# Two experts of a top-k mixture start on half of their tokens, and the rest of the top-k runs between their jobs

## What was changed

The first 16 rounds give each pair's best 128 tokens, and these alone are listed and turned. Experts 0 and 1 begin with eight early jobs, each of which holds the first tile of two batches; then eight late jobs hold their second tiles and the left-over tokens; from expert 2 on jobs are as before. There are still 64 jobs. Round 17 runs while the lists are turned, two more run before the first job, and the other 14 run on VectorE, two inside each of the first seven jobs; after the seventh the second half of the lists is made and turned, and TensorE waits for it in its queue. A round has three operations: the values go straight into the list, and the batch's row is added to 16 or 17 rounds' places at once. In early jobs ScalarE, not VectorE, makes the high part of the tokens.

```diff

+        EARLY_ROUNDS = P // 8
+        RAMP_ROUNDS = 3
+        BOTH = 2
+
+
+        class Job:
+
+            def __init__(self, e, tiles, lefts, opens, closes, piece_of):
+                self.e, self.tiles, self.lefts = e, tiles, lefts
+                self.opens, self.closes, self.piece_of = opens, closes, piece_of
+
+        JOBS = []
+        for e in range(BOTH):
+            for b in range(0, B, 2):
+                JOBS.append(Job(e, ((b, 0), (b + 1, 0)), (), False, False, None))
+        EARLY = len(JOBS)
+        for e in range(NE):
+            for b in range(0, B, 2 if e < BOTH else 1):
+                if e < BOTH:
+                    tiles, lefts = ((b, 1), (b + 1, 1)), (b, b + 1)
+                    prepared = b // 2 if e == BOTH - 1 else None
+                else:
+                    tiles, lefts = ((b, 0), (b, 1)), (b,)
+                    prepared = b - 1 if e < NE - 1 and 1 <= b <= PIECES else None
+                JOBS.append(Job(e, tiles, lefts, b == 0, lefts[-1] == B - 1,
+                                None if prepared is None else (e + 1, prepared)))
+        NJ = len(JOBS)
+        JOBS_TO_END = [1 + max(i for i, job in enumerate(JOBS) if job.e == e) for e in range(NE)]
+
...
+        late_bank = flat["t"][:, 2 * KC * B:]
...
                 def best_eight(r):
-                    done = ROW_STEPS + 5 * r
+                    done = ROW_STEPS + 3 * r
+                    eight = slice(r * 8, r * 8 + 8)
                     if r >= 1:
                         v.wait_ge(N["row_steps"], done)
-                    v.max(best8[:], score[:]).then_inc(N["row_steps"], 1)
+                    v.max(best[:, eight], score[:]).then_inc(N["row_steps"], 1)
                     v.wait_ge(N["row_steps"], done + 1)
-                    v.tensor_scalar(best[:, r * 8:r * 8 + 8], best8[:], 1.0, None, ALU.mult) \
-                        .then_inc(N["row_steps"], 1)
-                    v.max_index(place8[:], best8[:], score[:]).then_inc(N["row_steps"], 1)
-                    v.wait_ge(N["row_steps"], done + 3)
-                    v.tensor_scalar(place[:, r * 8:r * 8 + 8], place8[:], batch_base[:, 0:1], None, ALU.add) \
-                        .then_inc(N["row_steps"], 1)
-                    v.match_replace(score[:], best8[:], score[:], -1.0).then_inc(N["row_steps"], 1)
-
-                for r in range(ROUNDS):
+                    v.max_index(place_int[:, eight], best[:, eight], score[:]).then_inc(N["row_steps"], 1)
+                    v.wait_ge(N["row_steps"], done + 2)
+                    v.match_replace(score[:], best[:, eight], score[:], -1.0).then_inc(N["row_steps"], 1)
+
+                def list_rows(r0, r1):
+                    v.wait_ge(N["row_steps"], ROW_STEPS + 3 * r1)
+                    v.tensor_scalar(place[:, r0 * 8:r1 * 8], place_int[:, r0 * 8:r1 * 8], batch_base[:, 0:1], None,
+                                    ALU.add).then_inc(N["placed"], 1)
+
+                for r in range(EARLY_ROUNDS):
                     best_eight(r)
-                v.wait_ge(N["row_steps"], ROW_STEPS + 5 * ROUNDS)
-                for src, kept in enumerate((best, place)):
-                    v.tensor_scalar(left_lists[:, src, :], expert_hot[:], kept[:, MAIN:MAIN + 1], None, ALU.mult) \
-                        .then_inc(N["left_listed"], 1)
-
+                list_rows(0, EARLY_ROUNDS)
+                best_eight(EARLY_ROUNDS)
                 v.wait_ge(N["lists_turned"], 1)
-                v.tensor_copy(row_col[:].rearrange("p t q -> p (t q)"), flat["rec0"][:, NT * PAIRS:2 * NT * PAIRS]) \
-                    .then_inc(N["lists_ready"], 1)
-                v.tensor_copy(left_row[:], flat["rec0"][0:B, 2 * NT * PAIRS + NE:2 * NT * PAIRS + 2 * NE]) \
-                    .then_inc(N["lists_ready"], 1)
-                v.tensor_copy(gate_col[:].rearrange("p t q -> p (t q)"), flat["rec0"][:, 0:NT * PAIRS]) \
-                    .then_inc(N["lists_ready"], 1)
-                v.tensor_copy(left_gate[:], flat["rec0"][0:B, 2 * NT * PAIRS:2 * NT * PAIRS + NE]) \
-                    .then_inc(N["lists_ready"], 1)
+                v.tensor_copy(row_col[:, 0, :], flat["rec0"][:, PAIRS:2 * PAIRS]).then_inc(N["early_ready"], 1)
+                v.tensor_copy(gate_col[:, 0, :], flat["rec0"][:, 0:PAIRS]).then_inc(N["early_ready"], 1)
                 v.wait_ge(N["spread"], 1)
-                v.tensor_copy(b1_col[:], flat["rec1"][:, 0:NE * HC]).then_inc(N["lists_ready"], 1)
+                v.tensor_copy(b1_col[:], flat["rec1"][:, 0:NE * HC]).then_inc(N["b1_ready"], 1)
+                for r in range(EARLY_ROUNDS + 1, EARLY_ROUNDS + RAMP_ROUNDS):
+                    best_eight(r)
+
+                def late_lists():
+
+                    list_rows(EARLY_ROUNDS, ROUNDS)
+                    v.wait_ge(N["placed"], 2)
+                    for src, kept in enumerate((best, place)):
+                        v.tensor_scalar(left_lists[:, src, :], expert_hot[:], kept[:, MAIN:MAIN + 1], None, ALU.mult) \
+                            .then_inc(N["left_listed"], 1)
+                    v.wait_ge(N["lists_turned"], 2)
+                    v.tensor_copy(row_col[:, 1, :], late_bank[:, PAIRS:2 * PAIRS]).then_inc(N["late_ready"], 1)
+                    v.tensor_copy(left_row[:], late_bank[0:B, 2 * PAIRS + NE:2 * PAIRS + 2 * NE]) \
+                        .then_inc(N["late_ready"], 1)
+                    v.tensor_copy(gate_col[:, 1, :], late_bank[:, 0:PAIRS]).then_inc(N["late_ready"], 1)
+                    v.tensor_copy(left_gate[:], late_bank[0:B, 2 * PAIRS:2 * PAIRS + NE]).then_inc(N["late_ready"], 1)
+
...
                         v.wait_ge(N["up_mm"], (q - 1) * HC)
+                    if q < EARLY:
+                        v.wait_ge(N["tok_hi_done"], q + 1)
+                        v.tensor_tensor(out=tok_lo2[:, slot, :, 0:MAIN].bitcast(F32R), in0=turn_bank,
+                                        in1=tok_hi2[:, slot, :, 0:MAIN], op=ALU.subtract).then_inc(N["tok_ready"], 3)
+                        return
                     v.tensor_copy(tok_hi2[:, slot, :, 0:MAIN].bitcast(F32R), turn_bank).then_inc(N["tok_hi_done"], 1)
                     v.wait_ge(N["left_tok_ready"], e + 1)
-                    v.tensor_copy(tok_hi2[:, slot, :, MAIN:CAP].bitcast(F32R), left_hi[:, e % 2, :, b:b + 1]) \
+                    b, n = job.lefts[0], len(job.lefts)
+                    v.tensor_copy(tok_hi2[:, slot, :, MAIN:MAIN + n].bitcast(F32R), left_hi[:, e % 2, :, b:b + n]) \
                         .then_inc(N["tok_ready"], 1)
-                    v.tensor_copy(tok_lo2[:, slot, :, MAIN:CAP].bitcast(F32R), left_lo[:, e % 2, :, b:b + 1]) \
+                    v.tensor_copy(tok_lo2[:, slot, :, MAIN:MAIN + n].bitcast(F32R), left_lo[:, e % 2, :, b:b + n]) \
                         .then_inc(N["tok_ready"], 1)
                     v.wait_ge(N["tok_hi_done"], q + 1)
                     v.tensor_tensor(out=tok_lo2[:, slot, :, 0:MAIN].bitcast(F32R), in0=turn_bank,
...
+                r = EARLY_ROUNDS + RAMP_ROUNDS
+                for q, job in enumerate(JOBS):
+                    if q + 1 < NJ and q + 1 != EARLY:
                         split_tokens(q + 1)
                     act_rest(q, 0)
                     act_rest(q, 1)
-                    if 1 <= e < NE - 1 and 1 <= b <= PIECES:
-                        n = (e + 1) * PIECES + b
-                        v.wait_ge(N["w_hi_done"], n)
-                        v.tensor_tensor(out=piece(w_lo, e + 1, b - 1).bitcast(F32R), in0=piece(w_raw, e + 1, b - 1, True),
-                                        in1=piece(w_hi, e + 1, b - 1), op=ALU.subtract).then_inc(N["w_lo_done"], 1)
+                    if r < ROUNDS:
+                        best_eight(r)
+                        r += 1
+                    if job.piece_of is not None:
+                        en, i = job.piece_of
+                        v.wait_ge(N["w_hi_done"], en * PIECES + i + 1)
+                        v.tensor_tensor(out=piece(w_lo, en, i).bitcast(F32R), in0=piece(w_raw, en, i, True),
+                                        in1=piece(w_hi, en, i), op=ALU.subtract).then_inc(N["w_lo_done"], 1)
                     act_rest(q, 2)
                     act_rest(q, 3)
-                    act_left_rest(q)
+                    if q >= EARLY:
+                        act_left_rest(q)
+                    if q + 1 == EARLY:
+                        split_tokens(q + 1)
+                    if r < ROUNDS:
+                        best_eight(r)
+                        r += 1
                     if q >= 1:
                         finish(q - 1)
-                finish(PAIRS - 1)
+                    if q == EARLY - 2:
+                        assert r == ROUNDS
+                        late_lists()
+                finish(NJ - 1)
...
-                act.wait_ge(N["lists_ready"], 5)
-
-                for q in range(PAIRS):
-                    e, b = divmod(q, B)
+                act.wait_ge(N["b1_ready"], 1)
+
```

(190 more changed lines are left out.)

3 lines of the change are left out of this document (removed).

## The program it belongs to

```python
capacity = max(1, int(Sz * CAP_FACTOR / E) + 1)          # 1024 * 2 / 8 + 1 = 257
scores = jax.nn.softmax(jnp.einsum('bsd,ed->bse', x, router_w), axis=-1)
scores_t = jnp.swapaxes(scores, 1, 2)
gate_vals, sel_idx = jax.lax.top_k(scores_t, capacity)   # per batch and expert
tokens = x[b_idx, sel_idx]
h = jnp.einsum('becd,edh->bech', tokens, w1) + b1[None, :, None, :]
h = jax.nn.gelu(h, approximate=False)                    # hidden size 1024
y = jnp.einsum('bech,ehd->becd', h, w2) + b2[None, :, None, :]
out = jnp.zeros_like(x).at[b_idx, sel_idx].add(y * gate_vals[..., None])
```

## The kernel as it stood

| | |
|---|---|
| time, median of 3 | 2705.31 us |
| the profiled execution: its time, its span | 2698.76 us, 2697.0 us |
| busy over the span | PE 85%, DVE 72%, ACT 49%, POOL 37% |
| 40 slices of the span, tenths, from slice 24 on: PE | 97600899999999998 |
| the same slices: PEclk | 98755999999999999 |
| DVE, a split of an activation part (L1283) | x256, mean 691 ns |
| DVE, the sum of bias and product (L1301) | x64, mean 692 ns |

### Profiler output for the unedited kernel

One profiled execution on the slowest core, in us unless ns is written; L12 is line 12 of the kernel. 1 busy time (PEld: TensorE's weight loads), 2 busy tenths in 40 slices (PEclk: granted clock), 3 DMA queues, 4 the chain that ended last, 5 costly groups with the idle time before them and its releaser, 6 DMA issues. The chain is left out here.

```text
span 2697.0 us, 53446 instructions
## 1 busy us (share of the span) xinstructions
PE 2300.7 (85%) x18493; PEld 2177.1 (81%) x18493; DVE 1941.7 (72%) x5128; ACT 1322.5 (49%) x3500; POOL 984.7 (37%) x1072
## 2 busy tenths in 40 slices
PE   3599999999999999999999997600899999999998
PEld 2488888888888888888888886500899999999998
DVE  2478888888888788888888887499445545555543
ACT  1345555555565565555555553200455545554543
POOL 2223333343333333333333332120444444444443
PEclk7799999999999999999999998755999999999999
DMA  1012122122221221221221211210223323323222
GB/s 54 18 39 42 39 48 43 39 49 44 46 43 41 44 45 41 51 41 40 50 43 38 48 40 38 68 62 0 44 45 75 76 44 79 72 44 75 46 43 28
DMA packets 346619, 125.60 MB, mean 47 GB/s; under 512 B 280928, under 2 KB 339760, under 8 KB 346224
## 3 DMA queue, kind: packets, MB, share of 16 engines
q1 hardware_dynamic: 321264, 88.48, 14.6%
q0 software_dynamic: 25088, 33.70, 7.7%
HBM read 54.69 MB, written 33.88 MB: 33 GB/s over the span
## 5 line engine op out<-in xcount | busy, mean ns | idle before, releaser
L1539 POOL DMA_INDIRECT out_dram<-ys,row_col x128 | 214.9, 1679 | 394.5 <-DVE ys L1308 374.9
L1069 PE MATMUL gram<-mk,k_diag 128*128 128x96 f32 (+2 forms) x2048 | 262.1, 291 | 49.8 <-DMA k_diag<-k_pair 49.8
L1069 PEld LDWEIGHTS gram<-mk,k_diag 128*128 128x128 f32 x2048 | 255.0, 206 | 57.2 <-DMA k_diag<-k_pair 57.2
L1020 PEld LDWEIGHTS rec_banks<-ap,d_diag 128*128 128x128 f32 x2048 | 233.9, 192 | 75.4 <-issue 75.2
L1420 PE MATMUL bank<-w_hi,act_lo 128*128 128x256 f32 x1024 | 288.2, 281 | 0.0
L1418 PE MATMUL bank<-w_hi,act_hi 128*128 128x256 f32 x1024 | 288.1, 281 | 0.0
L1419 PE MATMUL bank<-w_lo,act_hi 128*128 128x256 f32 x1024 | 288.1, 281 | 0.0
L1020 PE MATMUL rec_banks<-ap,d_diag 128*128 128x96 f32 x2048 | 241.7, 276 | 52.8 <-DVE d_diag L816 52.8
L1283 DVE TENSOR_TENSOR act_lo<-act_full,act_hi 128x512 fp32r<-128x512 f32 x256 | 175.0, 691 | 127.3 <-ACT act_hi L1381 127.1
L960 PE MATMUL rec_banks<-mk,s_diag 128*128 128x96 f32 x2048 | 238.8, 275 | 1.5 <-DVE s_diag L243 1.5
L960 PEld LDWEIGHTS rec_banks<-mk,s_diag 128*128 128x128 f32 x2048 | 234.9, 193 | 1.7 <-issue 1.7
(11 more groups left out here) (250 smaller groups left out, 6733.5 us busy)
## 6 DMA issues: line engine op xcount, KB each, us to landing
k_diag<-k_pair SPq DMA_DIRECT2D x256, 64.0 KB, 2.3
t_diag<-t_pair SPq DMA_DIRECT2D x128, 128.0 KB, 3.6
w_raw<-in_L_ffn_w_dram SPq DMA_DIRECT2D x16, 1024.0 KB
x<-in_L_attn_x_dram SPq DMA_DIRECT2D x64, 128.0 KB
xr<-in_L_attn_x_dram SPq DMA_DIRECT2D x64, 128.0 KB
out_dram<-x SPq DMA_DIRECT2D x64, 128.0 KB
h_rows<-h SPq DMA_DIRECT2D x64, 128.0 KB
tok<-h_rows,row_col POOLq DMA_INDIRECT x128, 2.8
```

The lines of the kernel that those rows point to most:

```text
L1020: ins = pe.matmul(twice(h_, j), d_diag[:, u].rearrange("p g i -> p (g i)"), repeated(moving), start=False, stop=True, skip_group_check=True)
L1069: ins = pe.matmul(window(gram, u, U), k_diag2[:, kc_ % 2, u].rearrange("p g i -> p (g i)"), window(keys, u, U), start=True, stop=True)
L1539: pool.indirect_dma_start(out_rows, bass.IndirectOffsetOnAxis(ap=row_col[:, t, q:q + 1], axis=0), ys[:, q % RING, t, :], None, compute_op= ...
```

## A guess before measuring

Before the first job VectorE's chain of rounds bounds the kernel, behind it TensorE. A stream starting 79 us earlier, less 15 given back, saves 64 us: 2705 - 64 = 2641 us, range 2626 to 2657.

## Timing with the edit

Faster: a run takes 2.6% less time than it did.

The changed kernel takes 2636.96 us (median of 4, 2630.81 to 2640.1) against 2707.78 us beside it (median of 4): a ratio of 0.9743, 95% interval 0.9709 to 0.9776, or 70.8 us less. The forecast was 2641 us, 2626 to 2657.

What follows compares the result with a forecast made beforehand.

Steps and rivals of the forecast that it cites:

- The start of the job stream: Ahead of the first job: seventeen rounds and 0.7 us of listing put the first gather 67 us behind round one, 79 earlier.
- the two rounds that stay between the first gather and the first job: Before the first job: two ramp rounds (7.8 us) hide under the gather, so gather to first up matmul stays 9.0 us.
- TensorE doesn't stop in the early jobs: Early jobs: VectorE needs 12.8 us against TensorE's 12.0, and double buffers hide the lag until the late lists.
- The way to the other side: Early jobs: delayed splits stop TensorE, clock 0.50, eight jobs cost 96 us more, handover 6: 2728 us; slower given 0.04.
- The wait for the late lists: TensorE's queue after the early jobs: VectorE lags 2.6 us in the first job, 0.7 in each next six; wait about 9.
- The late gather: At the handover to late jobs: the gather outlasts the one job that covers it by about 3 us.
- The clock: TensorE's clock, at 0.50 in the idle stretch before, may fall for a moment: 2 us.
- the weights of expert 2: In the job stream: expert 2's weights wait for a down product, costing 1 us.
- Given back: In the job stream: losses set against the 79 us earlier start, 15 us in all.

## Looking back

### Why the prediction was right, and which terms were mis-sized

The main cause: 14 of the 33 top-k rounds moved from ahead of the first job, where TensorE stood idle, into the first seven jobs, where VectorE had gaps and TensorE stays busy. With all 33 rounds put back ahead of the first job and the rest of the change kept, the time from the first MAX8 (the first operation of the search) to the end was 935.0 us against 887.1: the move is worth 47.9 of the 68.0 us that the change takes from that stretch (955.1 us before). It saves 54.3 us at the start of the job stream and costs 6.5 us in the stream.

**The start of the job stream, forecast 79 us earlier: right.** It came 79.0 us earlier, 76.2 us behind the first MAX8 instead of 155.2. Three runs split it up:

- 15.2 us are cheaper rounds. With rounds of three operations alone, all ahead of the jobs, the start was at 140.0 us. Of this 33 x 0.21 = 7 us are the two short copies of a round, and 8 us are what those copies lost to GpSimd (below).
- 9.4 us (140.0 - 130.5) come from the first list: with all rounds ahead, but the list of the best 128 made after 16 rounds, its turn, the gathers and the turn of the tokens run under the later rounds.
- 54.3 us (130.5 - 76.2) are the 14 rounds moved into the jobs, 3.88 us each.

The forecast had the two rounds that stay between the first gather and the first job hide wholly under the gather. They don't quite: ScalarE had the high part of the first tokens at 1820.51 us, VectorE ended its last round at 1821.88 and began the low part at 1822.16, and TensorE waited for that. From the first gather to the first up matmul passed 9.5 us, with 9.0 forecast.

**TensorE doesn't stop in the early jobs: right.** From 1829.4 to 1902.3 us it was busy for all of the 72.9 us at a granted clock of 1.00, beside VectorE's 71.86. The way to the other side, in which the delayed splits stop TensorE in every early job and halve its clock, didn't come; it didn't even in the run that kept the split but had the rounds of five operations, where the wait for the late lists grew only from 9.5 to 12.1 us. No run shows what it is worth that in early jobs ScalarE, not VectorE, makes the high part of the tokens; in the kernel before one such copy took VectorE 0.69 us.

**The wait for the late lists, forecast 9 us: the sum right (9.5), the step behind it mis-sized.** The forecast had VectorE 2.6 us late after the first job and 0.7 us later with each of the next six, from 12.8 us of work per early job. The sums of bias and product, one per job, show where VectorE stands (timeline of the kernel after, then of a run whose rounds in the jobs searched 256 of the 1024 columns, so that VectorE had time to spare):

```profile
1849.29 0.67 DVE L1349 TENSOR_TENSOR y_sum<-bank,b_row 128x512 f32<-128x512 f32 x1
...
1861.36 0.67 DVE L1349 TENSOR_TENSOR y_sum<-bank,b_row 128x512 f32<-128x512 f32 x1
...
1909.61 0.67 DVE L1349 TENSOR_TENSOR y_sum<-bank,b_row 128x512 f32<-128x512 f32 x1
```

```profile
1841.13 0.69 DVE L1349 TENSOR_TENSOR y_sum<-bank,b_row 128x512 f32<-128x512 f32 x1 [2.50 <-PE bank L1499]
...
1900.60 0.69 DVE L1349 TENSOR_TENSOR y_sum<-bank,b_row 128x512 f32<-128x512 f32 x1 [2.40 <-PE bank L1499]
```

Counted from the first up matmul (1823.72 and 1821.77 us), the first sum comes at 25.6 against 19.4 us, 6.2 us late, and the sixth at 85.9 against 78.8 us, 7.1 us late. So nearly all of the lag arises at once: until the first sum VectorE has four rounds to do, two in each of two iterations, while TensorE has two up products and one down. After that it loses 0.2 us per job, not 0.7 (12.8 less the forecast's 12.0 for TensorE would even be 0.8): an iteration of VectorE takes 12.06 us ((1909.61 - 1849.29) / 5) and not 12.8, against 11.9 of TensorE ((1900.60 - 1841.13) / 5). A round takes 3.77 of it, from its MAX8 at 1852.60 us to the split behind it at 1856.37, and all but the two rounds 4.5, less than the 5 that were read from busy times: operations that follow each other overlap (two splits of 0.69 us take 1.28). It is luck that the two errors cancel; 2.6 + 6 x 0.7 = 6.8 us stands against 7.1. The rest of the wait is the list path: with the short searches TensorE still waited 2.3 us, and as long with all rounds ahead of the jobs.

**The late gather, forecast to outlast the covering job by 3 us: wrong, it costs nothing.** No wait of TensorE for it is in the profile. The late lists lie ready at 1913.3 us, GpSimd issues the three gathers of the first late job from 1913.59 on, and the turn follows right behind the covering job's last up matmul:

```profile
1912.68 0.58 PE L1497 MATMUL gram<-tok_hi,w_hi 128*128 128x258 f32 x1
...
1913.59 0.94 POOL L1601 DMA_INDIRECT tok_left<-h_rows,left_row  x1 [11.15 <-DVE left_gate L1287]
...
1916.15 0.95 POOL L1616 DMA_INDIRECT tok<-h_rows,row_col  x1 [0.30 <-issue]
...
1919.80 0.29 PE L1510 MATMUL bank<-ident,tok_left 8*128 8x8 f32 x2
```

The last gather lands 2.7 us behind its issue, at 1918.9, so the gathers were done 5.6 us after the lists. The covering up product took from 1912.68 to 1919.8 us, and the gathers fit in that. Part of it is luck: its first 12 matmuls ran at the lower clock (below). At the stream's 0.119 us each its 48 matmuls would have ended at 1918.4, by this estimate half a microsecond too early.

**The clock, forecast 2 us, and the weights of expert 2, forecast 1 us: right in size.** Behind the 9.5 us wait TensorE was granted 0.50, its lower level (1.2 GHz), for 3.6 us. The list's own operations take 0.9 of them, and in the other 2.7 us pass 12 matmuls (18 less the 6 of the list), which take 1.4 us in the stream (4214 in 500 us, 8.4 per us): 1.3 us are lost. The expert's weights cost one wait of 1.1 us: ScalarE waited for a down product before it could prepare them, and the next gelu stood behind it.

**The sum.** Given back were 11.0 us where 15 were forecast, and the 3 us of the late gather are most of the difference. The terms seen in the trace (9.5 for the wait, 1.3 for the clock, 0.9 for the list's operations on TensorE, 1.1 for the weights) make 12.8; the 1.8 us too much are within the 2.0 by which two executions of one unchanged stream differed, and no cause is given for them. Forecast was 79 - 15 = 64 us from 2705 (the kernel before took 2707.78 beside this one), measured 79.0 - 11.0 = 68.0 in the traces and 70.8 between the medians, where the first stage varies too.

### What to carry to other kernels

Where a long chain on one engine stands ahead of a stream that is bound by another, look for the first point at which the stream can begin and split the chain there. What the rest costs then depends on how much of it fits into the gaps that the first engine has in the stream: here 54.3 us of rounds cost 6.5. A lag of the filled engine doesn't grow evenly: look at the first iteration, in which the bound engine has less to do than later, and at the first place where its queue waits for the filled engine's last result. Look at the short operations of a chain that runs beside GpSimd: here a copy of 0.16 us took up to 2.13 there.

### What the runs showed of the hardware

VectorE's short copies were held up by GpSimd, the long searches weren't. Timelines of the kernel before: GpSimd, which makes low weights, then VectorE, a copy ahead of that and a round beside it:

```profile
1750.44 9.27 POOL L1508 TENSOR_TENSOR w_lo<-w_raw,w_hi 128x1024 fp32r<-128x1024 f32 x4 [11.87 <-ACT w_hi L1352]
```

```profile
1743.19 0.16 DVE L1224 TENSOR_SCALAR best<-best 64x8 f32<-64x8 f32 x1
...
1756.35 1.22 DVE L1222 MAX8 best<-score 64x8 f32<-64x1024 f32 x1
1757.61 2.13 DVE L1224 TENSOR_SCALAR best<-best 64x8 f32<-64x8 f32 x1
1759.65 0.07 DVE L1226 MATCH_VALUE_LOAD place<-best,score 64x8 f32 x1
1759.72 1.21 DVE L1226 FIND_INDEX8 place<-best,score 64x8 uint32<-64x1024 f32 x1
1760.97 0.22 DVE L1228 TENSOR_SCALAR place<-place,batch_base 64x8 f32<-64x8 uint32 x1
```

A copy of 8 columns takes 2.13 us instead of 0.16; one GpSimd operation of that time takes 2.3. The stretched copy ends at 1759.74 us, and GpSimd's fourth operation at 1759.71. MAX8, FIND_INDEX8 and MATCH_REPLACE8 keep 1.20 to 1.22 us. With rounds of three operations the stretching is gone, 33 rounds in 128.3 us against 143.9 (7 of the difference are the copies' own time), while GpSimd's operations still take 9.28 us for four. The Trainium skill, "SBUF — State Buffer", section "Who interferes with whom", says that a tensor_scalar can take the pair of ports that VectorE shares with GpSimd, and that the one that comes second waits for the whole instruction, while an instruction with at most one SBUF input outside the two-port modes doesn't contend. This case's trace agrees: 2.13 us against 0.16 for the tensor_scalar, 1.21 in either case for the searches.

TensorE's clock fell behind shorter waits too. In the run whose rounds in the jobs searched 256 columns TensorE waited only 2.3 us for the late lists (1900.5 to 1902.8 us), and the stretch behind that was granted 0.60 in the mean (length, busy us of PE, PEld, DVE, ACT and POOL, PEclk, DMA share, GB/s):

```profile
1900.50:1902.80 2.30, 0.06 (x1) 0.00 (x0) 2.12 (x6) 0.00 (x0) 0.00 (x0) 1.00 0.00 0
1902.80:1906.00 3.20, 3.15 (x17) 2.95 (x18) 0.49 (x4) 0.48 (x1) 1.29 (x2) 0.60 0.00 0
```

Here 15 matmuls from 1903.51 us on take 3.4 us, where the stream takes 0.119 each: 1.6 us are lost, no less than the 1.3 behind the 9.5 us wait (0.50 over 3.6 us). With all rounds ahead of the jobs the wait was 2.3 us as well, and the clock fell likewise (0.55 from 1948.9 to 1952.3 us). So in these runs a wait cut to a quarter kept the whole cost of the clock. Behind the wait of 1.1 us in the changed kernel the granted clock stayed at 1.00.
